# A transformer layer with routed experts: the q and k projections of a slot placed behind the value product of their step

## The chip, the cores and the metric

One core of a Trainium2 chip runs the whole program. The metric is the device time of one execution in microseconds (us), lower is better.

## What is computed

```python
xn  = layernorm(x) * gamma + beta                      # x: 4 batches, 512 tokens, 128 wide
q, k, v = split(xn @ w_qkv)                            # 16 heads of 64
qr, kr = rotate(q), rotate(k)                          # rotary position encoding
probs  = softmax(qr @ kr.T / 8)                        # per head, 512 x 512
x = layernorm(x + (probs @ v) @ w_out + b_out)
scores = softmax(x @ router_w.T + router_bias)         # 32 experts, the best 4 per token
routed = sum of gate * down_e(silu(gate_e(x)) * up_e(x)) over a token's 4 experts
x = layernorm(x + routed + shared_down(silu(shared_gate(x)) * shared_up(x)))
```

All in float32. Attention covers 4 batches x 16 heads.

## The kernel before

Each engine has its own instruction stream, written out by hand; semaphores tie them together. Nothing is scheduled automatically: the order in which an engine's function issues its instructions is the order in which they run.

**Slots and steps.** The attention stage walks over 32 *slots*, one for each batch and pair of heads (`SLOTS`, 8 pairs in each of 4 batches), with two more slots at the end to drain. A slot has four *steps* (j = 0 to 3), one for each tile of 128 query rows. The work is staged over slots: in slot s the scores of slot s are computed, the probabilities of slot s-1 are turned and multiplied with v, the head outputs of slot s-2 are projected, and q and k of slot s+2 are made.

**TensorE, per step** (the loop at lines 659 to 698):
- `score` (lines 438 to 452): the scores of two heads for 128 rows, each as three products of split high and low parts, six matmuls in all, with 64 rows of the array for each head. It waits for `rotated` (q and k of the slot, at j = 0) and for `exped` (the exponentials that free one of the 3 score banks).
- `turn_probs` (454 to 466): eight 128x128 transposes of the probabilities of slot s-1.
- `project_v` (548 to 567), at j = 0: one tile of v, three matmuls with the full array.
- `project_qk` (483 to 503), at j = 1 (at j = 2 in slot 0, by `qk_step`), for q (m = 0) and k (m = 1): three matmuls of 512 columns each with the full array, into the banks MISC_0 and MISC_1.
- `mix` (468 to 481): the value product, the turned probabilities times v, for the step before: at step j of slot s it handles number 4s+j-5. It writes the two heads to the two halves of 64 rows of one bank. It waits for both copies of the turned probabilities (`probsT_a_done`, `probsT_b_done`) and, for the first of four, for `headT_done`, ScalarE's copy of the head before.
- `project_out` (569 to 585), at j = 2: the output projection of slot s-2. It waits until q and k of slot s+2 have left MISC_0 and MISC_1.
- At j = 3 of some slots: transposes of normalised rows, the router's logits (`route_logits`, 523) or the ranks of the chosen experts (`route_ranks`, 533). The routing of batch b (0 to 2) runs in the slots 8b+11 to 8b+15.

**VectorE, per step** (1422 to 1484): two row maxima (`max_row`, line 1180), one copy of turned probabilities (1188), parts of `add_y` (1206). At j = 1, behind the copy, `turn_q` (1139 to 1148) multiplies q with the cosines (1146) and the sines (1147) and frees MISC_0. In the slots 8b+13, 8b+14 and 8b+15 a part of the routing follows it at j = 1: `route_soft` (1242), `route_pick` (1262, with lines 1265 and 1267) or `route_slots` (1296).

**ScalarE, per step** (963 to 997): two exponentials (line 927), one copy of turned probabilities (946). At j = 0 also `keep_v` (906), at slot boundaries `keep_head` (914 to 918); at j = 1, behind the copy, `keep_k` (908 to 912) takes k out of MISC_1. At j = 2 of the slots 0 to 17 it issues two transfers of 1 MB each that clear a table in device memory (`clear_rows`, line 937).

**SyncE**, for each slot: `swap` (362 to 372) waits for `q_flat_done`, then issues four transfers that exchange the halves of the heads (32 rows each) of q, and the same for k (`k_flat_done`).

**GpSimd**, for each slot: `turn_sum` (1671 to 1684) adds the swapped q (1678), scales k and swapped k (1681, 1682) and adds them (1684); `turn_parts` (1686 to 1696) splits both into high (1692) and low parts (1695). The last of these lets `score` of that slot go. From slot 18 on it also fills and scatters rows for the experts.

After the attention stage come the rest of the routing, the shared expert, 40 groups of expert tiles and the last normalisation. The change touches none of them.

Of the kernel before, what the change touches and what calls it, by code (L numbers as in the profile page):

```python
# [62 lines left out]
def layer_program(nc, x, gamma, beta, wqk, wv, wout, bout, rope, router_w, router_b, route, places, shared_w,  # L63
                  expert_w, rows, choices, out):
    with ExitStack() as ctx:
# [210 lines left out]
        def lives(p):  # L276
            return 0 <= p < SLOTS
# [11 lines left out]
        def qk_step(s):  # L289

            return 2 if s == 0 else 1
# [132 lines left out]
        def _(pe):  # L424
# [29 lines left out]
            def turn_probs(p, j):  # L454

                n = 4 * p + j
                if j == 0:
                    pe.wait_ge(exped, 8 * p + 8)
                for a in range(2):
                    positive(pe, (probsT_a_done, probsT_b_done)[a], n)  # L460
                    if p == 0 and j == 0 and a == 0:
                        pe.wait_ge(v_kept, 3)
                    for i in range(TILES):
                        mm = nc.tensor.transpose(psum[:, (TURN_A, TURN_B)[a], i * P:(i + 1) * P],  # L464
                                                 probs[:, 2 * (p % 2) + a, i, j * P:(j + 1) * P], ident[:])
                    mm.then_inc(probs_turned, 1)
# [192 lines left out]
            for s in range(LAST):  # L659
                for j in range(TILES):  # L660
                    if lives(s):
                        score(s, j)
                    if lives(s - 1):
                        turn_probs(s - 1, j)
                    if s == 0 and j == 0:
                        swap_first(1, 0)
                        swap_first(1, 1)
                    for m in v_tasks(s, j):
                        project_v(s, m)
                    if j == qk_step(s) and lives(s) and lives(s + 2):  # L670
                        project_qk(s + 2, 0)
                        project_qk(s + 2, 1)
                    if 4 * s + j - 5 >= 0 and lives((4 * s + j - 5) // 4):
                        mix((4 * s + j - 5) // 4, (4 * s + j - 5) % 4)
                    if s == LAST - 1 and j == 1:
                        shared_gate(0)
                    if j == 2 and lives(s - 2):
                        project_out(s - 2)
                    if j == 3:
                        for b in range(1, BATCH):  # L680
                            if s == first_norm_slot(b):
                                pe.wait_ge(k_flat_done, s + 3)
                                positive(pe, y_added, 2 * (s - 2) + 1)
                                turn_normed(0, b)
                        for b in range(BATCH - 1):
                            if s == second_norm_slot(b):
                                pe.wait_ge(y_added, 2 * (s - 2) + 1)
                                turn_normed(1, b)
                            if s == logits_slot(b):
                                pe.wait_ge(y_added, 2 * (s - 2) + 1)  # L690
                                route_logits(b, MISC_1)
                            if s == rank_slot(b):
                                pe.wait_ge(y_added, 2 * (s - 2) + 1)
                                route_ranks(b, MISC_1)
                        if s == SLOTS - 1:
                            table_turn(0)
                    if s == SLOTS and j == 1:
                        table_sum(0)
# [1171 lines left out]
```

## Time and profile before

| | us |
|---|---|
| three runs | 715.76, 717.22, 712.4 |
| median | 715.76 |
| the profiled execution's own time | 719.07 |
| its span, first to last instruction | 717.3 |
| TensorE busy | 652.8 |
| VectorE busy | 518.9 |
| GpSimd busy | 465.4 |
| ScalarE busy | 411.2 |

The span covers one execution and lies inside its time. The mean clock granted to TensorE is 0.971 of full speed. Busy times overlap, and the attention stage takes the span from about 20 to 525 us.

How to read the rows: a timeline row has the start in us from the span's start, the duration, the engine, the line of the kernel, the operation, what is written and read, the shapes and how many instructions are merged in it. In brackets stands how long the engine was idle before it and what ended that. PE is TensorE's matmuls, PEld its weight loads, DVE VectorE, ACT ScalarE, POOL GpSimd, SPq and ACTq the queues in which SyncE and ScalarE issue transfers. The ends of matmuls are modelled, so that rows overlap a little; starts are what to compare. A mix appears as 4 instructions of line 479, the transposes of a step as 8 of line 464, an output projection as 16 of line 582.

### The profile page before, as it was taken

Reading aid. Unit: us, or ns where it says so; the run is one execution under the profiler, and the core shown is the slowest. Engines: PE = TensorE matmul, PEld = TensorE weight load, DVE = VectorE, ACT = ScalarE, POOL = GpSimd, SP = SyncE. Lnnn points to the kernel's source line nnn. Section 1 sums busy time; section 2 is a strip of 40 time slices with the busy share of each in tenths; the row PEclk is TensorE's granted clock in tenths of the full one; section 3 lists DMA queues with packets and bytes.
Section 4 is the critical chain, followed back from the end, with each engine's and each line's share of the span. In section 5 each row is a group of like instructions: output and inputs, shape, how many; then the busy total and the mean of one; then the engine's idle time right before and its main releaser. Section 6 shows DMA issues by size and latency. Waiting matters only on the chain. (4 is left out here: it accounts for less than half of the span.)

```text
span 717.3 us, 13894 instructions
## 1 busy us (share of the span) xinstructions
PE 652.8 (91%) x4254; PEld 386.6 (54%) x4254; DVE 518.9 (72%) x1334; ACT 411.2 (57%) x1005; POOL 465.4 (65%) x443
## 2 busy tenths in 40 slices
PE   4699999999999999999999999999989798877795
PEld 2365555555555555555565565565545465554552
DVE  6757777777788997787889777878877464564525
ACT  2556666566756646676555667655542276666623
POOL 6176776766766555598887899877354567676640
PEclk9889999999999999999999999999987799999999
DMA  6256445664444645521221111210075123333335
GB/s 227 94 160 209 155 148 163 206 213 156 147 153 149 215 143 182 188 75 43 54 72 43 35 43 46 62 52 16 22 278 186 58 77 98 92 98 88 90 138 189
DMA packets 56264, 87.16 MB, mean 122 GB/s; under 512 B 10496, under 2 KB 26112, under 8 KB 55040
## 3 DMA queue, kind: packets, MB, share of 16 engines
q1 hardware_dynamic: 30992, 37.77, 18.9%
q10 hardware_dynamic: 20592, 38.54, 14.7%
q0 software_dynamic: 4608, 9.97, 3.9%
q8 instruction: 35, 0.57, 0.3%
q14 instruction: 37, 0.30, 0.1%
HBM read 21.76 MB, written 48.76 MB: 98 GB/s over the span
## 5 line engine op out<-in xcount | busy, mean ns | idle before, releaser
L927 ACT ACTIVATE arena<-psum,neg_max 128x512 f32<-128x512 f32 x256 | 173.9, 684 | 181.5 <-DVE neg_max L1180 181.4
L1180 DVE TENSOR_REDUCE neg_max<-psum 128x1 f32<-128x512 f32 x256 | 164.8, 685 | 88.0 <-PE psum L450 86.2
L464 PE MATMUL psum<-ident,arena 128*128 128x128 f32 x1024 | 140.6, 281 | 2.0 <-ACT probsT L946 1.9
L479 PE MATMUL psum<-probsT,arena 128*64 128x512 f32 x512 | 138.0, 617 | 0.0
L464 PEld LDWEIGHTS psum<-ident,arena 128*128 128x128 f32 x1024 | 110.3, 141 | 49.7 <-issue 39.9
L1773 POOL DMA_INDIRECT choices<-headT,y_idx x80 | 78.8, 985 | 44.9 <-DVE headT L1573 26.3
L1681 POOL TENSOR_TENSOR qk_flat<-qk_flat,rope_sb 128x512 f32<-128x512 f32 x30 | 38.4, 1279 | 83.1 <-DMA qk_swap<-qk_flat 83.1
L1188 DVE COPY probsT<-psum 128x512 f32<-128x512 f32 x128 | 87.3, 682 | 2.6 <-PE psum L464 2.6
L1695 POOL TENSOR_TENSOR qk_lo<-qk_flat,qk_hi 128x512 fp32r<-128x512 f32 x60 | 77.1, 1285 | 4.7
L946 ACT ACTIVATE probsT<-psum 128x512 f32<-128x512 f32 x128 | 76.3, 596 | 5.1 <-PE psum L464 5.1
L450 PE MATMUL psum<-qk_hi,qk_lo 64*128 64x512 f32 x256 | 63.7, 493 | 9.9 <-ACT arena L927 6.5
L1206 DVE SCALAR_TENSOR_TENSOR x_tok<-psum,inv_sum,x_tok 128x128 f32<-128x128 f32 x256 | 71.5, 343 | 1.5 <-PE psum L582 1.4
L450 PEld LDWEIGHTS psum<-qk_hi,qk_lo 64*128 64x128 f32 x256 | 24.2, 185 | 79.6 <-issue 40.7
L1678 POOL TENSOR_TENSOR qk_flat<-qk_flat,qk_swap 128x512 f32<-128x512 f32 x30 | 38.3, 1276 | 38.7 <-DMA qk_swap<-q_sin 38.6
L1692 POOL TENSOR_TENSOR qk_hi<-qk_flat,ones_c 128x512 fp32r<-128x512 f32 x60 | 63.0, 1050 | 0.0
L1733 POOL DMA_INDIRECT rows<-x_rows,slot_idx x48 | 46.8, 975 | 14.7 <-issue 12.4
L1562 DVE TENSOR_TENSOR qk_swap<-psum,qk_swap 128x256 f32<-128x256 f32 x40 | 17.0, 424 | 51.2 <-ACT qk_swap L1033 47.8
L450 PE MATMUL psum<-qk_hi 64*128 64x512 f32 x256 | 51.0, 394 | 0.0
L450 PE MATMUL psum<-qk_lo,qk_hi 64*128 64x512 f32 x256 | 51.0, 394 | 0.0
L927 ACT ACTIVATION_READ_ACCUMULATOR arena<-psum,neg_max 128x1 f32 x256 | 50.5, 197 | 0.0
L582 PEld LDWEIGHTS psum<-wout_bufs,headT 64*128 64x128 f32 x512 | 31.1, 187 | 25.9 <-issue 25.2
L479 PEld LDWEIGHTS psum<-probsT,arena 128*64 128x64 f32 x512 | 25.3, 134 | 33.1 <-issue 32.4
(216 smaller groups left out, 1114.5 us busy)
## 6 DMA issues: line engine op xcount, KB each, us to landing
rows<-shared_sb ACTq DMA_DIRECT2D x36, 1024.0 KB, 6.0
qk_swap<-q_sin SPq DMA_DIRECT2D x120, 64.0 KB
qk_swap<-qk_flat SPq DMA_DIRECT2D x120, 64.0 KB
arena<-in_expert_w SPq DMA_DIRECT2D x4, 1536.0 KB, 13.1
probsT<-rows SPq DMA_DIRECT2D x160, 36.0 KB
arena<-choices SPq DMA_DIRECT2D x4, 1024.0 KB, 7.9
choices<-headT,y_idx POOLq DMA_INDIRECT x80
raw_bufs<-in_wqk SPq DMA_DIRECT2D x8, 128.0 KB, 4.5
```

What stands on the lines that cost most here:

```text
L450: mm = nc.tensor.matmul(psum[:, (2 * c + a) % SCORE_BANKS, :], left[HALF_ROWS[a]], right[HALF_ROWS[a]], start=(n == 0), stop=(n == 2))
L464: mm = nc.tensor.transpose(psum[:, (TURN_A, TURN_B)[a], i * P:(i + 1) * P], probs[:, 2 * (p % 2) + a, i, j * P:(j + 1) * P], ident[:])
L479: mm = nc.tensor.matmul(psum[HALF_ROWS[a], MIX, :], v_sb[:, j, pair // TILES, col:col + HEAD_DIM], probsT[:, n % 2, a, :], start=(j == 0), ...
L927: nc.scalar.activation(probs[:, 2 * (s % 2) + a, j, :], psum[:, u % SCORE_BANKS, :], ACT.Exp, bias=neg_max[:, s % 2, a, j:j + 1], accum_ou ...
L946: nc.scalar.activation(probsT[:, n % 2, 0, :], psum[:, TURN_A, :], ACT.Copy).then_inc(probsT_a_done, 1)
L1180: nc.vector.tensor_reduce(neg_max[:, s % 2, a, j:j + 1], psum[:, u % SCORE_BANKS, :], AX_X, ALU.max, negate=True).then_inc(maxed, 1)
L1188: nc.vector.tensor_copy(probsT[:, n % 2, 1, :], psum[:, TURN_B, :]).then_inc(probsT_b_done, 1)
L1206: ins = nc.vector.scalar_tensor_tensor(x_tok[:, n, :], psum[:, (MISC_0, MISC_1)[a], i * P:(i + 1) * P], inv_sum[:, p % 2, a, i:i + 1], x_t ...
L1692: nc.gpsimd.tensor_tensor(high, flat, ones_c[:, 0:1].broadcast_to([P, SEQ]), ALU.mult)\
L1695: nc.gpsimd.tensor_tensor(qk_lo[:, p % 2, m, :], flat, high.bitcast(F32), ALU.subtract)\
L1733: nc.gpsimd.indirect_dma_start(out=rows, out_offset=bass.IndirectOffsetOnAxis(ap=slot_idx[:, b % 2, i, k:k + 1], axis=0), in_=x_rows[:, i, ...
L1773: nc.gpsimd.indirect_dma_start(out=choices, out_offset=bass.IndirectOffsetOnAxis(ap=y_idx[:, q % 4, a:a + 1], axis=0), in_=y_tile[:, q % 4 ...
```

## The change

In TensorE's loop the two calls for q and k of slot s+2 are placed behind the call of `mix` of the same step. In step 1 of the slots 1 to 29 the order of the groups becomes: scores, transposes, mix, q, k, and then the scores of step 2. In slot 0, whose q and k stand in step 2, there is no mix yet, and in the slots 30 and 31 there are no projections of q and k. No instruction, operand or wait is added, removed or changed, and the streams of the other engines stay as they are.

```diff
@@ -667,11 +667,11 @@
                         swap_first(1, 1)
                     for m in v_tasks(s, j):
                         project_v(s, m)
+                    if 4 * s + j - 5 >= 0 and lives((4 * s + j - 5) // 4):
+                        mix((4 * s + j - 5) // 4, (4 * s + j - 5) % 4)
                     if j == qk_step(s) and lives(s) and lives(s + 2):
                         project_qk(s + 2, 0)
                         project_qk(s + 2, 1)
-                    if 4 * s + j - 5 >= 0 and lives((4 * s + j - 5) // 4):
-                        mix((4 * s + j - 5) // 4, (4 * s + j - 5) % 4)
                     if s == LAST - 1 and j == 1:
                         shared_gate(0)
                     if j == 2 and lives(s - 2):
```

## Rows read from the trace of the kernel before

**Rows 1.** The page, busy times and the span in 40 slices: TensorE and its granted clock.
```profile
PE 652.8 (91%) x4254; PEld 386.6 (54%) x4254; DVE 518.9 (72%) x1334; ACT 411.2 (57%) x1005; POOL 465.4 (65%) x443
...
PEclk9889999999999999999999999999987799999999
```

**Rows 2.** Timeline of TensorE, slot 8: step 1 from the transposes, then step 2.
```profile
148.28 1.09 PE L464 MATMUL psum<-ident,arena 128*128 128x128 f32 x8
149.12 0.48 PE L498 MATMUL psum<-xT_hi,wqk_lo 128*128 128x512 f32 x1
...
150.37 0.40 PE L502 MATMUL psum<-xT_lo,wqk_hi 128*128 128x512 f32 x1
150.69 1.08 PE L479 MATMUL psum<-probsT,arena 128*64 128x512 f32 x4
151.70 0.50 PE L450 MATMUL psum<-qk_hi,qk_lo 64*128 64x512 f32 x2
...
152.61 1.09 PE L464 MATMUL psum<-ident,arena 128*128 128x128 f32 x8
153.63 1.08 PE L479 MATMUL psum<-probsT,arena 128*64 128x512 f32 x4
154.64 1.16 PE L582 MATMUL psum<-wout_bufs,headT 64*128 64x128 f32 x16
```

**Rows 3.** Timeline of TensorE: scores behind a value projection, transposes behind a mix.
```profile
25.04 0.40 PE L429 MATMUL psum<-wv_hi,xT_hi 128*128 128x512 f32 x1
25.36 0.50 PE L450 MATMUL psum<-qk_hi,qk_lo 64*128 64x512 f32 x2
...
515.58 1.08 PE L479 MATMUL psum<-probsT,arena 128*64 128x512 f32 x4
516.59 1.09 PE L464 MATMUL psum<-ident,arena 128*128 128x128 f32 x8
```

**Rows 4.** Timeline of TensorE's weight loads, slot 14: the scores' first, behind a mix.
```profile
244.38 0.19 PEld L450 LDWEIGHTS psum<-qk_hi,qk_lo 64*128 64x128 f32 x2 [0.81 <-issue]
```

**Rows 5.** Timeline of slot 3, step 1: the transposes and ScalarE's copy of the head.
```profile
72.26 1.09 PE L464 MATMUL psum<-ident,arena 128*128 128x128 f32 x8 [0.19 <-ACT probsT L946]
...
72.56 0.62 ACT L918 ACTIVATE headT<-psum 128x512 f32<-128x512 f32 x1
```

**Rows 6.** Timeline of slots 14 and 15: routing on VectorE, and TensorE behind it.
```profile
244.28 0.22 DVE L1265 TENSOR_SCALAR picked<-marked 128x128 f32<-128x128 f32 x1
...
245.83 1.29 DVE L1180 TENSOR_REDUCE neg_max<-psum 128x1 f32<-128x512 f32 x2
...
249.11 1.09 PE L464 MATMUL psum<-ident,arena 128*128 128x128 f32 x8
...
251.67 0.49 PE L538 MATMUL psum<-picked,route_sb 128*128 128x128 f32 x2 [0.46 <-DVE x_tok L1206]
...
263.92 1.29 DVE L1180 TENSOR_REDUCE neg_max<-psum 128x1 f32<-128x512 f32 x2
...
266.64 1.09 PE L464 MATMUL psum<-ident,arena 128*128 128x128 f32 x8 [0.18 <-ACT probsT L946]
```

**Rows 7.** Timeline of the rotation for slots 3 and 10, up to the scores that need it.
```profile
64.89 1.27 POOL L1695 TENSOR_TENSOR qk_lo<-qk_flat,qk_hi 128x512 fp32r<-128x512 f32 x1
...
66.99 0.50 PE L450 MATMUL psum<-qk_hi,qk_lo 64*128 64x512 f32 x2
...
151.50 3.49 SPq L371 DMA_DIRECT2D qk_swap<-q_sin  x4
...
154.13 0.94 ACTq L937 DMA_DIRECT2D rows<-shared_sb  x2
...
162.79 1.27 POOL L1681 TENSOR_TENSOR qk_flat<-qk_flat,rope_sb 128x512 f32<-128x512 f32 x1 [2.50 <-DMA qk_swap<-qk_flat]
...
170.09 1.28 POOL L1695 TENSOR_TENSOR qk_lo<-qk_flat,qk_hi 128x512 fp32r<-128x512 f32 x1
...
173.17 0.50 PE L450 MATMUL psum<-qk_hi,qk_lo 64*128 64x512 f32 x2
```

## The prediction

> **What bounds the kernel now.** I read the page's totals first, then who waited for whom, then TensorE's timeline through one slot of the attention stage, then the same stretch on the other engines. TensorE is busy for 652.8 of 717.3 us, with a granted clock of 9 tenths or more (the 2.4 GHz level) from the fourth of the 40 slices on, through the attention stage [rows 1]. In attention (score starts of slot 0 at 20 us to about 525 us) it hardly waits: in slots 8, 9 and 10 a slot takes 14.71 us and TensorE has no gap at all. [rows 2] show what a reader should see there: every group starts where the one before it ends, so what counts is the distance from one group's start to the next one's. In step 1 of slot 8: turned probabilities at 148.28, the q and k products at 149.12, the value product (the mix) at 150.69, the next scores at 151.70. In 23 of the 29 slots that the change touches, step 1 as a whole takes 4.31 to 4.33 us. So in this stage the time is the sum of TensorE's groups, and a change of their order can act in three ways only: through what it costs TensorE to go from one kind of group to the next, through a wait that turns up in front of a moved group, and through what comes later for the engines that are fed by it.
>
> **Part 1: the cost of the seams.** All groups stay; 29 slots (1 to 29) have both the q/k products and a mix in step 1, and there the order turned, q/k, mix, scores becomes turned, mix, q/k, scores. Slot 0 has no mix there and slots 30 and 31 no q/k products.
> Before, from [rows 2]: turned to q/k 0.84 us (148.28 to 149.12), q/k to mix 1.57 (149.12 to 150.69), mix to scores 1.01 (150.69 to 151.70): 3.42 us.
> After, each seam from the nearest row. Turned to mix: 1.02 us (152.61 to 153.63, [rows 2]), not 0.84: eight 128x128 transposes followed by the mix, which writes two halves of 64 rows, take 0.18 us more than the same transposes followed by the full-width q/k products. Mix to q/k: no row of the trace has this seam with these operands. The mix takes 1.01 us in front of the scores and 1.01 in front of the output projection (153.63 to 154.64, [rows 2]), and 1.01 in front of full-width transposes (515.58 to 516.59, [rows 3]); the lowest that could stand is 0.84, if the full-width products could follow it as smoothly as they follow the transposes. I take 1.01, since the transposes are full-width too. Q/k to scores: in slot 0 the last product of a full-width value projection is followed by scores 0.32 us later (25.04 to 25.36, [rows 3]), the same as the last k product before the mix now (150.37 to 150.69, [rows 2]); so the q/k group keeps 1.57, at most 1.59.
> Sum after: 1.02 + 1.01 + 1.57 = 3.60 us, against 3.42: +0.18 us a slot. The ends are 3.43 (with 0.84 for the unseen seam), or +0.01, and 3.62, or +0.20. The saving that disappears is that of the one cheap seam, transposes followed by full-width products. For 29 slots: +5.2 us, between 0.3 and 5.8. In slot 15 the seam is covered: VectorE's chain of routing work sets the next wait there by itself (the maximum at 263.92 and a TensorE wait behind it, [rows 6]), so 28 slots count: **+5.0 us**.
> TensorE's weight loads show the same thing from the other side: ahead of the scores' first load behind the mix that queue sits idle for 0.81 us [rows 4], that is for nearly the whole mix. The Trainium skill, page "TensorE: Matmul & The Clock Gate", section "Architectural detail", says that TensorE's queue is a partial reorder window that can pull weight loads ahead of matmuls in flight. By that rule a load would be hidden wherever it stands and the order would cost nothing, a sum of 0 for this part; by that row it isn't hidden behind the mix. That is the first rival.
>
> **Part 2: the mix's own waits.** It moves up by 1.39 us (1.57 of q/k less the 0.18), so it starts 1.02 us behind the start of the transposes. It needs the probabilities turned one step earlier (copied long before) and ScalarE's copy of the previous head. In the slots where ScalarE is latest (3, 5, 11, 19 and 27; the other slots have 0.38 to 0.96 us to spare) the transposes start at 72.26 and the head's copy ends at 72.56 + 0.62 = 73.18 [rows 5], against a mix at 73.28: 0.10 us to spare. I cost this wait at 0; if 0.10 us isn't enough for the semaphore, it is 0.1 us in five slots. What would queue behind it is the q/k group and the scores.
>
> **Part 3: what is fed by q and k.** Q and k are ready 1.19 us later against the step's start (1.01 + 0.18), and 1.01 us later against the next scores, which themselves move by 0.18. VectorE's two rotary products for q start in plain slots about 1.5 us before the next scores; after, about 0.5 us before them. They take 2 x 0.6 us, so VectorE is free some 0.7 us after the scores' start; the scores end 1.02 us after it, where the maximum starts. Hidden, with 0.3 us left; without that cover it is up to 1.0 us later. ScalarE's copy of k (0.6 us) falls into the 1.9 us that ScalarE idles ahead of the next exponential, and is hidden as well.
> In the nine slots with routing work behind the rotary products (13 to 15, 21 to 23, 29), the cover is thinner. How much lateness is free is seen in slot 15: the maximum at 263.92 and the next transposes at 266.64, which waited for it through ScalarE [rows 6]: 2.72 us. In slot 14 the maximum starts at 245.83 and the transposes at 249.11 (3.28 us): 0.56 us to spare. There the rotary products end their turn at 244.28 and the routing work takes 1.55 us up to 245.83 [rows 6]. After, the rotary products start 0.95 us later in absolute time (0.76 against the moved scores): 0.2 us short. The maximum of step 3 and the addition that the ranking products wait for (251.67, already late by 0.46, [rows 6]) follow VectorE, which costs about 0.6 us more. Slots 22, 13, 21, 23 and 29 have at least 0.05 us left by the same sum, some because VectorE is late there now and q isn't what it waits for. Together: **+0.8 us**, between 0 and 3 (all six at 0.5 us).
>
> **Part 4: the swap, its transfers and GpSimd.** SyncE's eight transfers per slot wait for q and k, and so does GpSimd's rotation; both start 1.19 us later against the slot. GpSimd's chain is late already: for slot 10 the k part starts at 162.79, on the DMA, and its last instruction ends at 170.09 + 1.28 = 171.37; the scores that need it start at 173.17, 1.80 us later [rows 7]. Slots 8 to 11 and 18, 19 show 1.8 us, slots 4 to 7 and 12 to 17 between 1.8 and 5.3, later ones more than 4. The scores of a slot come 0.36 us later by two slots' seams, so 1.80 - 1.19 + 0.36 = 0.97 us are left. Slot 3 is the tightest: 66.16 to 66.99, 0.83 us [rows 7], of which nothing is left; I cost it at 0, and at 0.3 if the transfers slip a little. In slots up to 17 ScalarE's clearing of the table (2 x 1 MB; in slot 8 issued at 154.13, 2.6 us behind the first q transfer at 151.50, [rows 7]) shares the DMA engines with these transfers; in the later slots, without it, k arrives some 5 us sooner. What is queued behind SyncE's waits is only the next swap and a weight load.
>
> **Sum.** 5.0 + 0.8 = +5.8 us. The profiled execution took 719.07 us with a span of 717.3; it becomes 724.9 with a span of 723.1. Its time is 0.5% above the median of the runs shown (715.76), and I put the same 5.8 us on the median: **721.6 us**, 0.8% slower. The other stages don't change.
>
> **Rivals.**
> Free seams (not slower): the mix lets the q/k loads and products follow it as the transposes do, at 0.84 us. Speaks for it: full-width products follow transposes at 0.84 [rows 2]. Against it: the mix takes 1.01 in front of everything, full-width transposes among it [rows 3]. It decides wherever the unseen seam is under 0.9 us; then part 1 gives +0.3 at most, and with scores a little closer behind k (0.23 us in the place of 0.32, the distance inside the group) -2.3. Time: 714 to 717.
> Swaps behind the clearing (slower): the q transfers, issued 1.0 us nearer to the clearing's 2 MB, end behind it, and k's with them. For: in the early slots the k part waits for its DMA every time [rows 7]. Against: the clearing drains by itself whenever the swap is issued, and k has 0.97 us to spare. It decides once k lands over 1.0 us later than its own delay. One us beyond that is paid once in two slots (the path runs over two slots): 1.0 x 17 / 2 = 8.5 us. Time: 721.6 + 8.5 = 730.
> Faster by over 1% takes 7.2 us, 0.25 us a slot: nothing in the rows offers that.
>
> **How the numbers follow.** The forecast (own range 718.5 to 725) gets 0.60, free seams 0.20, late swaps or VectorE late in many slots 0.15, something unseen 0.05, half of it faster. A measurement of this kernel tells about 1% from no change; that bound, 722.9, lies close above the forecast, so a third of the forecast's share goes over it if its waits in part 3 and 4 come out high: slower 0.6 x 0.25 + 0.15 + 0.01 = 0.31, faster 0.03, within 1% 0.66. The range reaches from the free seams to most of the late swaps: 714.5 to 728.5.
>
> **What would show it.** In the profile after: mix 1.02 us behind the transposes, q/k 1.01 behind the mix, scores 1.57 to 1.59 behind q/k, so step 1 of a plain slot 4.50 us in place of 4.32 and the slot 14.89. Slot 15 keeps its length; slot 14 grows by nearly 1 us; no score of slots 4 to 17 waits for GpSimd. It is wrong if plain slots stay at 14.71, if their growth isn't in step 1, or if "TensorE scores waiting for GpSimd" appears among the waits.

## The result, and the profile after

| | before | after |
|---|---|---|
| median, us | 716.49 (712.40 to 717.82) | 723.87 (721.10 to 724.89) |
| profiled execution, us | 719.07 | 721.10 |
| its span, us | 717.3 | 719.3 |
| score start of slot 2 to that of slot 31, us | 448.33 | 454.10 |

The ratio is 1.0107, with a 95% interval of 1.0056 to 1.0157: slower, by 4.0 to 11.2 us; the medians differ by 7.4. The forecast was +5.8.

The two profiled spans differ by 2.0 us only, and here a reader must be careful. The stretch that the change touches, from the scores of slot 2 to those of slot 31, is 5.77 us longer. The rest of the two traces differs the other way: slot 2 begins at 50.79 us where it began at 52.27 (from 20 to 52 us TensorE's granted clock was 0.95 in this execution, and 0.84 in that of before), and some 2.3 us more are gained behind slot 31, in stages whose code is the same. One execution carries such differences, so the last row of the table is compared from here on, and the whole time goes by the medians.

The page after, busy times and TensorE's granted clock over the 40 slices (to be read against [rows 1]):

```profile
PE 655.1 (91%) x4254; PEld 385.9 (54%) x4254; DVE 518.1 (72%) x1334; ACT 414.3 (58%) x1005; POOL 465.9 (65%) x443
...
PEclk9999999999999999999999999999998899999998
```

The instructions are the same in number, and from slot 2 to slot 31 the granted clock is 1.00 in both. TensorE is busy 2.3 us longer though it computes the same. The timeline of TensorE in slot 8, step 1, against [rows 2]:

```profile
148.56 1.09 PE L464 MATMUL psum<-ident,arena 128*128 128x128 f32 x8
149.59 1.08 PE L479 MATMUL psum<-probsT,arena 128*64 128x512 f32 x4
150.59 0.19 PEld L498 LDWEIGHTS psum<-xT_hi,wqk_lo 128*128 128x128 f32 x1 [0.81 <-issue]
150.59 0.50 PE L498 MATMUL psum<-xT_hi,wqk_lo 128*128 128x512 f32 x1
...
151.86 0.40 PE L502 MATMUL psum<-xT_lo,wqk_hi 128*128 128x512 f32 x1
152.19 0.50 PE L450 MATMUL psum<-qk_hi,qk_lo 64*128 64x512 f32 x2
```

Transposes to mix 1.03 us, mix to q/k 1.00, q/k to scores 1.60: 3.63 us, where it was 3.42. Behind the mix, the weight-load queue stands idle for 0.81 us ahead of a full-width load too, as it did ahead of the scores' load in [rows 4]. The medians over slots 2 to 29 of the four steps, from score start to score start, are 3.63, 4.52, 3.84 and 2.91 us after, against 3.63, 4.32, 3.85 and 2.91 before. So a plain slot grew from 14.71 to 14.90 us, all of it in step 1.

The growth of the whole stretch by steps: step 0 +0.46 us, step 1 +6.14, step 2 -0.74, step 3 -0.09. Most slots grow by 0.16 to 0.24 us. Those that don't are slot 3 (-0.05), slot 5 (+1.06), slot 11 (+0.57), slot 14 (+1.44), slot 15 (-1.79), slots 19 and 24 (+0.33, +0.32), slot 27 (+0.11) and slot 30 (0.00). The same places as in [rows 6], VectorE's routing work and what TensorE waits for behind it, timeline of slots 14 and 15 after:

```profile
247.76 1.03 DVE L1267 TENSOR_TENSOR weights_tok<-picked,scores_r 128x128 f32<-128x128 f32 x1
...
248.82 1.29 DVE L1180 TENSOR_REDUCE neg_max<-psum 128x1 f32<-128x512 f32 x2
...
254.89 0.49 PE L538 MATMUL psum<-picked,route_sb 128*128 128x128 f32 x2 [1.25 <-DVE x_tok L1206]
...
265.97 0.17 DVE L1302 TENSOR_SCALAR slot_idx<-slot 128x16 uint32<-128x16 f32 x1
...
268.98 0.69 DVE L1311 TENSOR_TENSOR wout_bufs<-wout_bufs,weights_tok 128x512 f32<-128x512 f32 x1
...
271.95 0.51 PE L450 MATMUL psum<-qk_hi,qk_lo 64*128 64x512 f32 x2 [0.83 <-ACT arena L927]
```

The ranking products of slot 14 (L538) wait 1.25 us for VectorE where they waited 0.46. In slot 15 two VectorE instructions of the routing work are short, 0.17 and 0.69 us. Before, the same two lines had taken 1.05 and 1.80 us, and the scores at the slot's end had waited 1.78 us, as these rows of the timeline of before show (not among those of [rows 6]):

```profile
262.82 1.04 POOL L1692 TENSOR_TENSOR qk_hi<-qk_flat,ones_c 128x512 fp32r<-128x512 f32 x1
262.83 1.05 DVE L1302 TENSOR_SCALAR slot_idx<-slot 128x16 uint32<-128x16 f32 x1
...
266.42 1.27 POOL L1678 TENSOR_TENSOR qk_flat<-qk_flat,qk_swap 128x512 f32<-128x512 f32 x1 [1.22 <-DMA qk_swap<-q_sin]
266.44 1.80 DVE L1311 TENSOR_TENSOR wout_bufs<-wout_bufs,weights_tok 128x512 f32<-128x512 f32 x1
...
270.52 0.50 PE L450 MATMUL psum<-qk_hi,qk_lo 64*128 64x512 f32 x2 [1.78 <-ACT arena L927]
```

The reader is to see the ends: 262.83 + 1.05 = 263.88 on VectorE beside 262.82 + 1.04 = 263.86 on GpSimd; and the second runs for 0.55 us beyond GpSimd's end at 267.69. It looks as if VectorE stood still while GpSimd's instruction ran. In the trace of after, GpSimd's L1692 begins at 265.97 us as well, in the same hundredth as VectorE's L1302, and there VectorE's took 0.17 us and GpSimd's 1.08. Which of the two is held is settled within 0.01 us.

In step 1 of slot 11, one of the five in which ScalarE copies the head late, against [rows 5]:

```profile
194.37 1.09 PE L464 MATMUL psum<-ident,arena 128*128 128x128 f32 x8 [0.19 <-ACT probsT L946]
195.54 1.08 PE L479 MATMUL psum<-probsT,arena 128*64 128x512 f32 x4
```

The mix starts 1.17 us behind the transposes and not 1.02. Step 1 of slots 3, 5, 11, 19 and 27 grew from 4.58 or 4.59 to 4.93 to 4.96.

The waits that concern GpSimd, from the list of waits after (idle time, count, longest, all in us):

```profile
POOL qk_flat L1681 <- DMA qk_swap<-qk_flat: 66.1, 26, 7.0
...
POOL qk_flat L1678 <- DMA qk_swap<-q_sin: 59.1, 24, 16.9
```

Before, these were 83.1 us in 25 waits and 38.6 us in 13. GpSimd now waits for the q transfers in 24 slots, and no wait of TensorE's scores for GpSimd is in the list. Slot 18 shows that there was a short one all the same, with the mix, the end of the rotation and the scores that read it:

```profile
300.64 1.27 POOL L1695 TENSOR_TENSOR qk_lo<-qk_flat,qk_hi 128x512 fp32r<-128x512 f32 x1
...
300.95 1.08 PE L479 MATMUL psum<-probsT,arena 128*64 128x512 f32 x4
...
302.01 0.50 PE L450 MATMUL psum<-qk_hi,qk_lo 64*128 64x512 f32 x2
```

300.64 + 1.27 = 301.91, and the scores begin 0.10 us later. From the mix to the scores it is 1.06 us, where it is 1.01 when the scores wait for nothing: they waited 0.05 us for GpSimd. The 0.10 us is not time to spare, but the distance that is left when they do wait; it comes back in the experiments below wherever GpSimd is late. Slot 11 has 0.15 us and its mix still takes 1.01; slot 17 has 0.61, and slots 8, 9, 10 and 19 have 1.67 to 1.79.

### The profile page after: what moved, and what is told of

It is laid out like the page before. It is cut to its first block and busy times, and to the rows that moved or that the text cites. A ratio compares the mean times of both kernels' runs of the same rounds, so it can differ in the third digit from the quotient of the medians.

```text
span 719.3 us, 13894 instructions
## 1 busy us (share of the span) xinstructions
PE 655.1 (91%) x4254; PEld 385.9 (54%) x4254; DVE 518.1 (72%) x1334; ACT 414.3 (58%) x1005; POOL 465.9 (65%) x443
## 5 line engine op out<-in xcount | busy, mean ns | idle before, releaser
L1695 POOL TENSOR_TENSOR qk_lo<-qk_flat,qk_hi 128x512 fp32r<-128x512 f32 x60 | 77.4, 1291 | 4.7
L1692 POOL TENSOR_TENSOR qk_hi<-qk_flat,ones_c 128x512 fp32r<-128x512 f32 x60 | 63.3, 1055 | 0.0
```

Of the source, the lines that this page charges most:

```text
L1692: nc.gpsimd.tensor_tensor(high, flat, ones_c[:, 0:1].broadcast_to([P, SEQ]), ALU.mult)\
L1695: nc.gpsimd.tensor_tensor(qk_lo[:, p % 2, m, :], flat, high.bitcast(F32), ALU.subtract)\
```

## The experiments

After the result two theories stood for the 0.2 us in step 1. The prediction's, the **seam theory**: one seam, transposes followed by full-width products, is cheap (0.84 us), and the change loses it. Its rival, the **switch theory**: TensorE's matmuls here use the array in three splits, the full 128x128 (transposes, v, q/k), halves of 64 rows (scores, output projection) and halves of 64 columns (the mix). Going from one split to another costs about 0.2 us, and going on in the same split costs nothing. Step 1 of before has three such changes (scores, then transposes with q/k, then mix, then scores), that of after four. Both give 0.2 here; they differ for other orders. A third, the **lateness theory**, lays the growth to q and k being ready later: then step 1 itself would cost nothing, and an order in which q and k keep their place would be free.

The medians with intervals below come from runs that took turns with the kernel before on one chip. Stage times are those of the profiled execution, slot 2 to slot 31, against before.

**Q/k in front of the transposes.** An edit of the kernel before, for slots 1 to 29:

```diff
                         score(s, j)
+                    if s > 0 and j == qk_step(s) and lives(s) and lives(s + 2):
+                        project_qk(s + 2, 0)
+                        project_qk(s + 2, 1)
                     if lives(s - 1):
...
-                    if j == qk_step(s) and lives(s) and lives(s + 2):
+                    if s == 0 and j == qk_step(s) and lives(s) and lives(s + 2):
```

> From the kernel before, with q and k ahead of the transposes: scores, q, k, transposes, mix, scores. Switch theory (TensorE pays some 0.2 us for every change between full-array groups, the scores' and output projection's 64-row halves and the mix's 64-column halves): step 1 has three changes as in the kernel before, so it stays at 4.32 us (4.30 to 4.42) and the median within 1 us. Seam theory, as the prediction put it (it is the seam from transposes to full-width products that is cheap, and it is lost here too, with 1.02 us for transposes before the mix): 0.90 + 1.57 + 1.02 + 1.01 = 4.50 us, 5 us more in all. Lateness theory (the changed kernel is slower because q and k come later): q and k come 0.84 us earlier here, so no slower than before, and GpSimd's spare time ahead of the scores of slots 8 to 11 grows from 1.80 to about 2.6 us.

Timeline of TensorE, slot 8, from the q/k products of step 1:

```profile
148.41 0.50 PE L498 MATMUL psum<-xT_hi,wqk_lo 128*128 128x512 f32 x1
...
149.67 0.40 PE L502 MATMUL psum<-xT_lo,wqk_hi 128*128 128x512 f32 x1
149.91 1.04 PE L464 MATMUL psum<-ident,arena 128*128 128x128 f32 x8
150.87 1.08 PE L479 MATMUL psum<-probsT,arena 128*64 128x512 f32 x4
151.88 0.50 PE L450 MATMUL psum<-qk_hi,qk_lo 64*128 64x512 f32 x2
```

Q/k to transposes takes 1.50 us, the cheap seam in the other direction, then 0.96 and 1.01. Step 1 has a median of 4.37 us, where the seam theory asked for 4.50. The switch theory comes nearer, with 0.05 us over the 4.32 that it would give by itself. Its price isn't the same at every change, though: set against the same group followed by its own split, leaving the transposes costs 0.12 to 0.18 us (0.96 to 1.02 against 0.84), leaving the q/k products 0.07 to 0.10 (1.57 and 1.60 against 1.50), and leaving a mix, by the experiment with two of them below, 0.15 (1.01 against 0.86). The weight loads show what differs. In this order, from q/k to the transposes, they run ahead of the products:

```profile
149.67 1.03 PEld L464 LDWEIGHTS psum<-ident,arena 128*128 128x128 f32 x8
```

The load queue isn't idle before this row, and it begins 0.24 us ahead of the first transpose (149.91). In the kernel after, where scores stand in front of the transposes, the same loads begin with them at 148.56, behind 0.36 us of idle time.

The lateness theory expected GpSimd's spare time to grow from 1.80 to 2.6 us in slots 8 to 11. It fell, to between 0.70 and 1.27: VectorE copies the turned probabilities before it takes up q, the transposes now come later, and so the rotary products start 7.70 us behind the slot's start in slot 8, where it was 6.44 before (and 7.55 after). This edit doesn't make VectorE's part of q early, and so it can't speak against lateness.

The stage took 1.56 us longer. The whole run measured 719.88 us against 715.07, a ratio of 1.0069 (1.0033 to 1.0105), which is 3.2 us more than its stage shows. So it was run again in five rounds, with the same edit:

> The kernel with q and k ahead of the transposes once more, in five rounds: its median stood 4.8 us above the kernel before, though the trace shows only 1.6 us in slots 2 to 31. If the trace tells all, the median is 1 to 3 us above the kernel before. If there is a cost that the one profiled execution didn't show, it is again 4 to 6 us above.

On another chip it took 714.93 us against 714.92, a ratio of 1.0011 (0.9984 to 1.0037), under the 1 to 3 us that its trace led to expect; step 1 is again 4.37, the stage +1.70. The two traces agree in step 1 and in the plain slots (+0.02 to +0.05 us), the two medians don't; what the first had more is open.

That the stages agree too is chance, and this is worth a look. The kernel is the same, but slot 15 changed against before by -2.04 us in the first trace and by -0.35 in the second, slot 11 by +0.69 and -0.67. In slot 15 it is the two engines again, first trace, then second (L1305 and L1695 are L1302 and L1692 of before):

```profile
264.54 0.31 DVE L1305 TENSOR_SCALAR slot_idx<-slot 128x16 uint32<-128x16 f32 x1
264.77 1.04 POOL L1695 TENSOR_TENSOR qk_hi<-qk_flat,ones_c 128x512 fp32r<-128x512 f32 x1
```

```profile
262.65 1.04 POOL L1695 TENSOR_TENSOR qk_hi<-qk_flat,ones_c 128x512 fp32r<-128x512 f32 x1
262.66 1.07 DVE L1305 TENSOR_SCALAR slot_idx<-slot 128x16 uint32<-128x16 f32 x1
```

One execution of one kernel has VectorE ahead of this instruction of GpSimd, another has it 0.01 us behind. Of the routing work in this slot L1305 took 0.31 us in the first trace and 1.07 in the second, L1297 0.28 and 1.43, L1314 0.69 and 1.80, and the slot as a whole differs by 1.69 us. And in slot 18 of the second trace the scores do wait for GpSimd, 0.37 us, and begin 0.10 us behind its end (299.13 + 1.27 = 300.40):

```profile
299.13 1.27 POOL L1698 TENSOR_TENSOR qk_lo<-qk_flat,qk_hi 128x512 fp32r<-128x512 f32 x1
...
300.51 0.50 PE L450 MATMUL psum<-qk_hi,qk_lo 64*128 64x512 f32 x2 [0.37 <-POOL qk_lo L1698]
```

**Q in front of the mix, k behind it.** The kernel before with

```diff
                         project_qk(s + 2, 0)
-                        project_qk(s + 2, 1)
                     if 4 * s + j - 5 >= 0 and lives((4 * s + j - 5) // 4):
                         mix((4 * s + j - 5) // 4, (4 * s + j - 5) % 4)
+                    if j == qk_step(s) and lives(s) and lives(s + 2):
+                        project_qk(s + 2, 1)
```

> From the kernel before, with only k behind the mix: scores, transposes, q, mix, k, scores. Switch theory: four changes as in the changed kernel, so step 1 is 4.50 to 4.54 us, and the score start of slot 31 less that of slot 2 grows by 5.6 us. Seam theory: 0.84 + 0.88 + 1.01 + 0.88 and the scores' 0.90 = 4.51 us, the same. Lateness theory: VectorE's part of q isn't late here, so at most half of the growth of the changed kernel, under 3 us. Both of the first two expect VectorE's maxima in slots 13, 14 and 22 no later against the scores than in the kernel before (0.33, 0.43, 0.21 us).

Step 1 has a median of 4.52 us, the same as after: one full-width group behind the mix costs the change, however much of q/k stands in it. Both the switch and the seam theory gave this number; the lateness theory, by which q isn't late here, gave less. The run took 719.98 us against 715.07, a ratio of 1.0067 (1.0038 to 1.0095), the stage +5.56, of which 1.52 is slot 16, at a lower clock.

**V behind the mix.** The q/k products stay, and the value projections of steps 0 (slots 1 to 28) move:

```diff
-                    for m in v_tasks(s, j):
-                        project_v(s, m)
+                    if s == 0:
+                        for m in v_tasks(s, j):
+                            project_v(s, m)
...
                         mix((4 * s + j - 5) // 4, (4 * s + j - 5) % 4)
+                    if s > 0:
+                        for m in v_tasks(s, j):
+                            project_v(s, m)
```

> From the kernel before, with the value projection of step 0 behind the mix in slots 1 to 28, q and k where they were. Switch theory: one change more in step 0 of 28 slots, so step 0 grows from 3.63 to about 3.82 us and the time by 28 x 0.195 = 5.5 us, though neither q nor k is later against its step. Lateness theory: no change, as q and k keep their place and v has more than a slot to spare.

Slot 8, step 0, TensorE:

```profile
143.51 1.09 PE L464 MATMUL psum<-ident,arena 128*128 128x128 f32 x8
144.53 1.08 PE L479 MATMUL psum<-probsT,arena 128*64 128x512 f32 x4
145.54 0.50 PE L427 MATMUL psum<-wv_hi,xT_lo 128*128 128x512 f32 x1
...
146.43 0.50 PE L450 MATMUL psum<-qk_hi,qk_lo 64*128 64x512 f32 x2
```

Step 0 went from 3.63 to 3.82 us and step 1 stayed at 4.33. So the 0.19 us belongs to any full-width group that is put between a mix and scores, not to q and k, their transfers or their readers: the lateness theory is out for this part. The seam theory isn't, since the transposes lose their full-width successor here too. The run: 717.07 against 715.07, 1.0039 (1.0016 to 1.0063). The stage grew by 2.28 only: 28 x 0.19 = 5.3 us, less 1.95 in slot 15, where VectorE's instruction came 0.01 us ahead of GpSimd's, and other waits that shifted.

**Two mixes side by side.** The other way round: take a change away. The mix of step 2 is moved into step 3, in front of that step's own:

```diff
-                    if 4 * s + j - 5 >= 0 and lives((4 * s + j - 5) // 4):
-                        mix((4 * s + j - 5) // 4, (4 * s + j - 5) % 4)
+                    for n in ((), (), (), (4 * s - 3, 4 * s - 2))[j] or ((4 * s + j - 5,) if j < 2 else ()):
+                        if n >= 0 and lives(n // 4):
+                            mix(n // 4, n % 4)
```

> From the kernel before, with the mix of step 2 moved into step 3, in front of that step's own: step 2 is scores, transposes, output projection, step 3 scores, transposes, mix, mix. Switch theory: step 2 loses one change (the output projection and the scores use the same 64-row halves), step 3 has none more, so the two steps together go from 3.85 + 2.91 = 6.76 us to about 6.58, and the time falls by 31 x 0.18 = 5.5 us, to 711. Seam theory: transposes to output projection isn't seen in the trace; at 1.02 it gives the same 0.16 to 0.18 us. Rival: the engines that copy and take maxima set the time here, since step 2 shrinks to 2.85 us, and nothing is gained, or the later mix lets VectorE's copy wait and the time grows.

Slot 8, steps 2 and 3, TensorE:

```profile
151.28 1.09 PE L464 MATMUL psum<-ident,arena 128*128 128x128 f32 x8
152.31 1.16 PE L582 MATMUL psum<-wout_bufs,headT 64*128 64x128 f32 x16
153.22 0.48 PE L450 MATMUL psum<-qk_hi,qk_lo 64*128 64x512 f32 x2
...
154.12 1.09 PE L464 MATMUL psum<-ident,arena 128*128 128x128 f32 x8
155.14 1.94 PE L479 MATMUL psum<-probsT,arena 128*64 128x512 f32 x8
157.01 0.50 PE L450 MATMUL psum<-qk_hi,qk_lo 64*128 64x512 f32 x2
```

Two mixes in a row take 1.87 us instead of two times 1.01, and a plain slot 14.58 instead of 14.71 us: 0.13 less for one change less, where both theories had 0.16 to 0.18. It took 708.42 us against 715.07, a ratio of 0.9887 (0.9849 to 0.9925), with the stage at -6.36: 28 x 0.13 = 3.6 us from the changes, and the rest in slots that had a wait (among them 12: -0.59, 15: -1.33, 19: -1.32, 20: -0.60, 27: -1.55; slot 14 grew by 0.56). No run took these waits apart, so 2.8 of the 6.36 us are not explained by the changes of split. It was run again in five rounds:

> The kernel before with the pair of mixes once more, in five rounds, as the candidate that beats both kernels: if its 6.6 us hold, the median is 708 to 710 us and the interval excludes both kernels; if they came from the chip of that call, within 2 us of the kernel before.

709.96 us against 715.06, 0.9922 (0.9895 to 0.9948), the stage -8.63. This version beats both kernels.

**The same on top of the change.** The kernel after, with the pair:

> The changed kernel with the mix of step 2 moved into step 3, ahead of that step's own. Switch theory: the switch that the change adds in step 1 and the one that this takes out of step 2 are independent, so step 1 stays at 4.51 us and steps 2 and 3 shrink by the 0.13 us of the paired kernel; in the median the changed kernel's 7 us less 6 us, 1 us above the kernel before (between -1 and +4). Rival: the gain of the pair came from slack that the changed kernel's later q and k use up, and the result stays near the changed kernel's, 5 us or more above the kernel before.

Step 1 at 4.52 and step 2 at 2.84 us: the two edits add up in these steps, as the switch theory says, and plain slots are 0.04 to 0.05 us longer than before. The stage is 0.94 us longer than before's, of which 1.14 is slot 12, whose step 0 ran at a lower clock (5.19 us in the place of 3.63), and the run measured 715.72 against 715.06, a ratio of 1.0013 (0.9988 to 1.0039).

**The head's copy first.** For the 0.15 us in five slots, the kernel after with ScalarE's copy of the head in front of the value copy there:

```diff
+                    if s in (3, 5, 11, 19, 27) and j == 0:
+                        keep_head(s - 2)
                     for m in v_tasks(s, j):
...
-                    if j == 0 and lives(s - 2):
+                    if s not in (3, 5, 11, 19, 27) and j == 0 and lives(s - 2):
                         keep_head(s - 2)
```

> From the changed kernel, with ScalarE's copy of the head ahead of its copy of v in slots 3, 5, 11, 19 and 27, where the mix starts 1.17 to 1.19 us behind the transposes in the profile after, not 1.03. Theory: these 0.15 us are a wait for the head's copy, which ends 0.10 us ahead of the mix by its row, too little for the signal to arrive. Then the distance falls to 1.02 to 1.03 in the five slots (step 1 from 4.93 to about 4.78 us). Rival: the mix is late there for TensorE's own reasons (the transposes start behind a wait themselves), and the distance stays.

Slot 11, step 1, TensorE, one execution:

```profile
194.66 1.09 PE L464 MATMUL psum<-ident,arena 128*128 128x128 f32 x8 [0.20 <-ACT probsT L946]
195.68 1.08 PE L479 MATMUL psum<-probsT,arena 128*64 128x512 f32 x4
```

1.02 us in the place of 1.17, and 1.02 or 1.03 in all five slots. So the wait was for that copy, 0.15 us each, 0.75 us in all. In the kernel after, the mix starts 0.25 to 0.28 us behind the copy's end in each of the five. This says nothing of the whole time: the one execution took 722.53 us, and slot 16 was 1.77 us longer at a lower clock (see the last section). Slots 14 and 15, whose order is that of after, changed by +0.90 and -0.34 us against before here, and not by +1.44 and -1.79.

**The old order in the slots with routing.** The kernel after, with q/k in front of the mix in slots 13 to 15 and 21 to 23:

```diff
+                    if s in (13, 14, 15, 21, 22, 23) and j == qk_step(s) and lives(s) and lives(s + 2):
+                        project_qk(s + 2, 0)
+                        project_qk(s + 2, 1)
                     if 4 * s + j - 5 >= 0 and lives((4 * s + j - 5) // 4):
                         mix((4 * s + j - 5) // 4, (4 * s + j - 5) % 4)
-                    if j == qk_step(s) and lives(s) and lives(s + 2):
+                    if s not in (13, 14, 15, 21, 22, 23) and j == qk_step(s) and lives(s) and lives(s + 2):
```

> From the changed kernel, with the old order in slots 13 to 15 and 21 to 23 alone. Lateness theory for the routing slots (part 3 of the prediction): slot 14 grew by 1.44 us in the changed kernel because q came later there; with the old order it is back within 0.2 us of the kernel before (16.50 us), and slot 15 as well (17.62 us). Rival, VectorE's small instructions wait for whatever GpSimd instruction is running: the lengths of slots 14 and 15 depend on the phase between the two engines, which slots 1 to 12 have shifted, so that the two slots together stay away from 34.12 us though their order is the old one. The switch theory takes 6 x 0.2 = 1.2 us off the changed kernel in these slots.

Against before, slot 13 has +0.01 us, 14 0.00, 15 +0.14, 21 to 23 0.00. So the growth of slot 14 comes from the order inside these slots, not from where the slots before them had left the engines; the two traces with the order of after have +1.44 and +0.90 there. Of slot 15 this run says little. Its -1.79 is gone, but it is gone too with the head's copy first, where the order is that of after (-0.34), and it stands in the trace with v behind the mix, where q and k keep their place (-1.95). With the two traces of one kernel above (-2.04 and -0.35), slot 15 goes by which engine is first in that execution, often by 0.01 us, and no run shows that the change decides it. The run took 718.05 against 714.92, 1.0042 (1.0018 to 1.0067), though the stage is 6.82 us longer: 1.65 us of that is slot 16. Its stretch in the view by windows, this kernel first, then before (sum of time, busy us and count of PE, PEld, DVE, ACT and POOL, then the granted clock, DMA share and GB/s):

```profile
272.20:275.20 3.00, 3.00 (x11) 2.34 (x11) 2.33 (x6) 1.93 (x5) 1.11 (x1) 0.50 0.38 135
```

```profile
272.20:275.20 3.00, 3.00 (x18) 1.44 (x16) 2.62 (x8) 2.78 (x7) 1.56 (x2) 1.00 0.24 87
```

In the same 3 us TensorE ran 11 instructions at a clock of 0.50 (the 1.2 GHz level) and 18 at 1.00.

**A short rotation on GpSimd.** For the two engines: the kernel before, with GpSimd's rotation and split of q and k cut to 8 of 512 columns for slots 15, 16 and 17, so that the rest of their q and k stays unrotated and unsplit:

```diff
-                q_flat, k_flat = qk_flat[:, buf, 0, :], qk_flat[:, buf, 1, :]
-                k_swap = qk_swap[:, buf, 1, :]
+                cols = slice(0, 8 if p in (15, 16, 17) else SEQ)
+                q_flat, k_flat = qk_flat[:, buf, 0, cols], qk_flat[:, buf, 1, cols]
+                k_swap = qk_swap[:, buf, 1, cols]
...
```

> From the kernel before, with GpSimd's seven instructions for the rotation of slots 15, 16 and 17 cut from 512 to 8 columns (the rest of these columns is left unrotated and unsplit), so that GpSimd is nearly idle in slots 14 and 15. Theory of the two engines: VectorE's small instructions that read and write SBUF alone take there what they take when no GpSimd instruction is running: line 1267 0.36 us at most in the place of 1.26, line 1274 0.29 in the place of 0.83, line 1294 0.28 in the place of 1.42, line 1302 0.18 in the place of 1.05, line 1311 0.69 in the place of 1.80; slots 14 and 15 get shorter by 2 us or more together. Rival: these lengths come from VectorE's own chain of semaphores or from the transfers that run beside them, and stay within 0.2 us.

The same instructions of VectorE in slots 14 and 15:

```profile
244.90 0.29 DVE L1267 TENSOR_TENSOR weights_tok<-picked,scores_r 128x128 f32<-128x128 f32 x1
...
261.45 0.17 DVE L1302 TENSOR_SCALAR slot_idx<-slot 128x16 uint32<-128x16 f32 x1
...
264.81 0.69 DVE L1311 TENSOR_TENSOR wout_bufs<-wout_bufs,weights_tok 128x512 f32<-128x512 f32 x1
```

L1267 from 1.26 to 0.29 us, L1302 from 1.05 to 0.17, L1311 from 1.80 to 0.69; in this one execution slot 15 is 2.91 us shorter and slot 14 as long as before. These three of VectorE's instructions do stand still while GpSimd's long ones run. Not all that stay within SBUF do. L1271, a reduction with one input, took 0.28 us in before though GpSimd's L1695 ran beside it, and 0.28 in this run, with GpSimd idle. Before, then this run:

```profile
246.77 1.27 POOL L1695 TENSOR_TENSOR qk_lo<-qk_flat,qk_hi 128x512 fp32r<-128x512 f32 x1
...
247.63 0.28 DVE L1271 TENSOR_REDUCE row_stat<-weights_tok 128x4 f32<-128x128 f32 x1
```

```profile
247.63 0.28 DVE L1271 TENSOR_REDUCE row_stat<-weights_tok 128x4 f32<-128x128 f32 x1
```

The Trainium skill, page "SBUF — State Buffer", section "SBUF: two separate sides", says that the two engines share a pair of ports, which a VectorE instruction takes when it has two SBUF inputs (against a GpSimd instruction that reads SBUF) or runs in a two-port mode: whichever engine starts first holds the pair for its whole instruction, and the other is blocked. The durations of L1267 and L1311, with two inputs each, agree with it, and so does the race in slot 15; for L1302, with one input, no run shows in which mode it ran.

## Why the prediction came out as it did, step by step

**Part 1, the seams: the number held, the reading of it didn't.** +0.18 us a slot was forecast, 0.20 measured; the seam that no row showed, mix to q/k, was put at 1.01 and took 1.00. Over the 28 slots from 2 to 29 step 1 grew by 6.14 us; without the 0.75 us of the head's copy that is 5.39, against 5.0; 0.15 of it is slot 15, which was to pay nothing. But the prediction took the loss for that of a single cheap seam, and by that q/k in front of the transposes would have cost as much: it was 4.37 us and not 4.50. This one order tells the two readings apart; the others give nearly the same by both. The runs fit a cost for each change of the array's split: +0.20 for q/k or k alone behind the mix, +0.19 for v behind it, -0.13 for a pair of mixes, and +0.05 with the changes equal in number, so the price of one isn't fixed. The Trainium skill, page "TensorEngine Tiling (Array Packing)", section "Key Properties", says that changing the tiling mode drains TensorE; these five orders agree with it. The reorder window of the Trainium skill (page "TensorE: Matmul & The Clock Gate", section "Architectural detail"), which pulls weight loads ahead of matmuls in flight and which the prediction weighed, would by its sum have made the part 0. Within one split the loads do run ahead (by 0.24 us from q/k to the transposes); behind the mix the load queue idles for 0.81 us, whether scores or q/k follow, which speaks against it across such a change.

**Part 2, the head's copy: mis-sized.** Costed at 0, with 0.1 us in five slots as the other end. It is 0.15 us in each of slots 3, 5, 11, 19 and 27, 0.75 us together. The 0.10 us that was called spare was no cover: in these slots the mix starts 0.25 to 0.28 us behind the copy's end.

**Part 3, VectorE: slot 14 right in kind and too small, slot 15 not foreseen.** VectorE's rotary products start 0.59 us ahead of the next scores, as forecast (0.5; before 1.51). Slot 14 pays for it: +1.44 us, of which 0.19 is the seam, so 1.25 against 0.8. The 0.2 us that VectorE was to be short is 0.18 in step 2; the 0.6 us behind it came out as 1.08 in step 3. The growth follows the start of the rotary products in slot 14 across the runs: 6.69 us behind the slot's start with no growth in before, 6.69 and +0.41 with q in front and k behind, 7.59 and +1.44 after, 7.74 and +1.24 or +1.12 with q/k in front of the transposes. Slot 15 was to keep its length and is 1.79 us shorter in this trace, because VectorE's L1302 and L1311 weren't held by GpSimd there; other traces, of this order and of others, have it either way. The step that failed is that the prediction added fixed durations on VectorE, where the durations themselves depend on what GpSimd does at that moment. Slot 5 is the same in small: the scaling of the norm (L1109) takes 1.85 us for its four parts, where it was 1.12, and scores at 101.52 us wait 0.74 us for ScalarE; that step grew by 0.74, which no step of the prediction has. Slot 5 grew alike in the two experiments that keep this order in it (+0.87 and +1.07 us in all). Its cause was only read from the trace; no run isolated it.

**Part 4, GpSimd: nearly no wait, and for less reason than given.** No score of slots 4 to 17 waited, as forecast; that of slot 18 waited 0.05 us. The spare time was to be 0.97 us; it is 1.67 and more in slots 8 to 10 and 19, since there q and k's later start was absorbed by shorter waits for the k transfers, 0.15 in slot 11 and nothing in slot 18, where 0.10 us is the distance behind a wait. By these rows another 0.2 us of delay would have been paid there.

**The sum.** +5.77 us in the stage against +5.8: 6.14 in step 1, 1.25 more in slot 14, 0.74 in slot 5 and 0.23 in step 3 of slot 11, less 1.93 in steps 2 and 3 of slot 15 and about 0.7 in the rest. That the total agrees so closely is luck: what was put too low (0.4 in the seams, 0.75 for the copy, 0.45 in slot 14, 0.74 in slot 5, 0.23 in slot 11) stands against the 1.9 us of slot 15 and the 0.7 of the rest, which weren't foreseen. Had slot 15 gone as in the other trace with its order (-0.34 and not -1.79), the stage would be 7.2 us longer than that of before, by this estimate. The median says +7.4 with an interval of 4.0 to 11.2, which holds both; what the other executions of this kernel did in slot 15 wasn't traced, so the 1.6 us between stage and median stays open.

On its chances: the prediction gave 0.66 to staying within 1% and 0.31 to slower. The ratio of 1.0107, with an interval from 1.0056 to 1.0157, lies on both sides of that bound. The prediction names a third of the forecast's share for the slower side and then reckons with 0.25; with a third it would have been 0.36.

**The rivals.** Free seams: out, by 1.00 us from mix to q/k. Swaps behind the clearing: out as a cost of several us, as the scores waited 0.05 us for GpSimd in all, in slot 18. The wait itself exists: it was 0.37 us in slot 18 of one trace with q/k in front of the transposes. Faster by over 1%: out.

## What to carry to other kernels

Where TensorE has no gaps, write down for each group which split of the array it uses and count the changes around the loop: each one added cost 0.2 us here and the one removed gave 0.13, while another order with as many changes cost 0.05. Putting two mixes side by side made the whole kernel 0.8 to 1.1% faster, 3.6 us of it by the change saved. Read the seams between groups of the trace for that count, rather than for which pair of groups is cheap. And when VectorE's work on SBUF is shifted against GpSimd's, don't add its durations as they were: look at which instruction of GpSimd lies beside each of them, before and after. And before a difference in one slot is put down to a change, look whether a second trace of the same kernel has it: slot 15 differed by 1.69 us between two of them.

## What the runs showed of the hardware that was not expected

- Three of VectorE's instructions that read and write only SBUF took 1.05, 1.26 and 1.80 us beside GpSimd's, and 0.17, 0.29 and 0.69 with GpSimd's instructions cut short; a reduction beside GpSimd's took 0.28 either way. Which engine is first, in several traces by 0.01 us, goes with some 1.5 to 2 us of slot 15 in this kernel, and it fell differently in two executions of one kernel.
- In none of the twelve traces did the scores of a slot begin less than 0.10 us behind the end of the GpSimd instruction that they wait for (slots 2 to 31), or the first mix of a head less than 0.25 us behind the end of ScalarE's copy (slots 2 to 29). Gaps of that size are no time to spare here.
- TensorE's clock falls to 0.50 in slot 16 in three of the traces. In each the scores that open slot 16 had waited 1.77 or 1.78 us for ScalarE, as they did before; step 0 of slot 16 then took 5.33 us with the old order in the routing slots, 5.19 with the split q/k and 5.44 with the head's copy first, where it takes 3.86 both before and after. In before, and in the second trace with q/k in front of the transposes, the same wait of 1.78 us left the clock at 1.00, so the wait alone doesn't decide it. In a fourth, the kernel after with the pair, the clock fell in slot 12, behind a wait of 2.17 us for VectorE. What decides it was not tried.
